# Output projection of the second attention: bias-and-residual add moved from VectorE to a ScalarE copy and a GpSimd add

## Chip, cores, metric

One core of one Trainium2 chip runs the whole kernel in one launch. The metric is device time in microseconds (us), the median of several runs; lower is better. Engines are named as the profile names them: PE is TensorE (PEld its weight loads), DVE is VectorE, ACT is ScalarE, POOL is GpSimd, SP is SyncE, which issues most DMAs.

## What is computed

Two transformer blocks over 32 batches of 256 tokens with 256 features. The first has a correlation attention and a mixture of 8 experts (top 1), the second a masked attention with 16 heads and a quantised gated feed-forward network.

```python
x = x + L0_xattn(layernorm(x), ctx)        # one vector per batch, from correlations over all batches
x = x + L0_ffn(layernorm(x))               # top-1 of 8 experts
x = x + L1_xattn(layernorm(x), ctx, mask)  # softmax(q k^T / 4) v, then @ Wo.T + bo
x = x + L1_ffn(layernorm(x))               # act-quant, gate/up, act-quant, down
```

What matters here is the end of the third line, `x4 = x3 + (attention @ Wo.T + bo)`, and the start of the fourth, the layer norm of x4 and the quantisation of its result.

## The kernel before

A first phase (about the first 340 us) builds the correlation attention's output from all batches. Then a software pipeline runs all the rest, batch by batch, with about a dozen batches in flight at different depths, so that an engine works in turn on jobs of several batches.

The order on each engine is written by a table. `AT` gives each job a tick, `LATER[engine]` an offset to it on that engine, `CHUNKS` the number and distance of its chunks; one batch is 128 ticks. `pipeline(name, work)` sorts all (tick, batch, chunk) and calls `work` in that order, and each engine executes its stream strictly in this order, waiting on semaphores in front of an instruction where its input or its buffer isn't ready.

The jobs around the change, for one batch b:

- `norm`, `norm_T`: attention output divided by its sums on DVE (L1114, L1120), transposed by PE (L1283), copied by ACT to `otn` (L854).
- `o`: PE multiplies `otn` by `wo` into a bank of PSUM (L1290, the left half of `mx_pair`; semaphore `op_ready`). DVE then adds PSUM and `x3` into `x4` (L1127; `x4_made`). `x3` holds the residual with the bias `bo` already added by POOL (L712).
- `ln_c`: DVE takes statistics of `x4` (L897, L900, L902, L903; two of each of the first two).
- `absmax`: POOL forms the reciprocal standard deviation (L659, L661), ACT normalises `x4` into `on` (L795), DVE takes the absolute maximum per token (L1133) and small scales (L1135 to L1141).
- `quant`, `quant_T`: ACT scales and rounds (L858), DVE subtracts the rounding constant (L1146, `xq`), PE transposes, ACT copies (L863), and `gate_up` of this batch can start.

On DVE the table puts `o` at tick 629 of its batch, `ln_c` at 630, then `v` of batch b+2, `absmax`, the second `down` of batch b-1, `quant`, `k` of batch b+3 (L1080), and the first of eight `max` chunks of batch b+2 (L1102, row maxima of the attention scores, 128x1024 each). These eight, with the eight `gate_up` chunks (L1153) among them, fill the next part of the period; PE makes the scores for them (L1367).

On POOL the order around that point is `mask` of batch b+3 (L696 and L699, both behind a DMA of the mask), the standard deviation of `xn_a` of batch b+11 (L659, L661), then, in every fourth batch, eight indirect DMAs (`scatter`, L676), the first of which stands ahead of the standard deviation of `absmax`. On ACT the order is `norm_T`, one `exp`, `tile_T`, `route` (L806), then `h_T` (L886), another `exp` (L844), then `absmax`.

The entries `"o": -25` for ACT and `"o": 4` for POOL stand in `LATER` already, with no job of theirs behind them. With them the places of `o` would be tick 625 on ACT (after `route`, ahead of `h_T`) and 654 on POOL (after the standard deviation of `xn_a`, ahead of the first `scatter` and of the standard deviation of `absmax`).

Of the kernel before, what the change touches and what calls it, by code (L numbers as in the profile page):

```python
# [10 lines left out]
ALU = mybir.AluOpType  # L11
ACT = mybir.ActivationFunctionType
# [56 lines left out]
        "o": -25, "down": 6, "tile_T": 9, "route": -1,  # L69
    },  # L70
    "dve": {
        "o": -21,
        "k": -36, "norm": -12, "ln_a": -116, "quant": 8, "k_split": 1, "ln_c": -10, "ln_b": 7, "max_T": 33, "v": -7,
        "down": 11, "h_quant": 10, "absmax": -7, "xT_a": 5, "h_max": -8, "gate_up": -4, "max": 4, "tile_T": 11,
        "mask": -80, "gate": -58, "expert": 39, "sort": -73, "route": -6, "combine": 16,
# [19 lines left out]
BANKS = {  # L95
    "norm": [2, 1], "norm_T": [1], "o": [1], "quant_T": [2], "gate_up": [0, 2], "h_T": [1, 0], "down": [3, 3],
    "max_T": [3], "xT_b": [0], "q": [0], "v": [2], "xT_a": [1], "route": [0], "sort": [3], "tile_T": [2],
    "k": [0], "max": [1, 3],
}
# [35 lines left out]
def after(eng, sem, b, k=1, each=1):  # L135

    if b.exists:
        eng.wait_ge(sem, each * b.n + k)
# [12 lines left out]
def landed(eng, sems, b, each):  # L151

    if b.exists:
        eng.wait_ge(sems[b.par], b.turn() * each)
# [32 lines left out]
def build(nc, x, ctxT, mask, wq0, bq0, wout_r, bout, rwT, rb, ewT, eb, wqT, bq, wkT, bk, wvT, bv,  # L187
          woT, bo, wgT, wuT, wdT, out):
    with ExitStack() as ctx:
        def sb(name, shape, dt=F32):  # L190
            return ctx.enter_context(nc.sbuf_tensor(name, shape, dt))

        def sem(name):
            return ctx.enter_context(nc.semaphore(name))

        def sems(name, n):
            return [sem(f"{name}{i}") for i in range(n)]
# [71 lines left out]
        x3 = sb("x3", [P, 4, T, D])  # L269
        x4 = sb("x4", [P, 2, T, D])  # L270
# [101 lines left out]
        def halves(b):  # L372
            return b[:, :].rearrange("p (a c) -> p a c", a=2)


        consts = sem("consts")
        early_ld, raw_ld, w_ld = sem("early_ld"), sem("raw_ld"), sem("w_ld")
        z_made = sem("z_made")
        xa_ld, ca_ld = sems("xa_ld", 4), sems("ca_ld", 4)
# [11 lines left out]
        qs_ld, mx_ld, out_st = sems("qs_ld", 2), sems("mx_ld", 2), sems("out_st", 2)  # L391
# [16 lines left out]
        xbt_made, qp_ready, qh_made, ql_made, bo_added = (  # L408
            sem("xbt_made"), sem("qp_ready"), sem("qh_made"), sem("ql_made"), sem("bo_added"))
# [4 lines left out]
        onT_ready, otn_made, op_ready, x4_made = sem("onT_ready"), sem("otn_made"), sem("op_ready"), sem("x4_made")  # L414
# [186 lines left out]
        def _(pool):  # L601
# [55 lines left out]
            def rstd_of(i, b, made):  # L657

                pool.tensor_tensor(rs[:, i], ve[:, i], mhalf[:], ALU.pow).then_inc(rs_pow[i], 1)  # L659
                after(pool, rs_pow[i], b)  # L660
                pool.tensor_tensor(nm[:, i], mneg[:, i], rs[:, i], ALU.mult).then_inc(made, 1)  # L661

            def work(job, c, b):
                if job == "x2":
                    landed(pool, x_ld, b, 32)
                    pool.tensor_tensor(xl[:, b.par], xl[:, b.par], a0[:, b.par].unsqueeze(1).to_broadcast([P, T, D]),
                                       ALU.add).then_inc(x2_made, 1)
                if job == "xn_a":
                    after(pool, lna_var, b)
                    after(pool, xna_made, b.ago(1))  # L670
                    rstd_of(0, b, lna_rstd)
                if job == "scatter" and b.quad == FOUR - 1:
                    if c == 0:
                        pool.wait_ge(slots_made, b.four + 1)
                        after(pool, tT_ready, b.ago(2 * FOUR), 2, 2)
                    pool.indirect_dma_start(out=xs_d[b.four % 2],  # L676
                                            out_offset=bass.IndirectOffsetOnAxis(ap=slots[:, b.four % 3, c:c + 1], axis=0),
                                            in_=xnr[:, (FOUR * b.four + c // T) % XN, c % T], in_offset=None)\
                        .then_inc(sc_dma[b.four % 2], 16)
                if job == "gather":  # L680
                    if c == 0:
                        for i in range(2):
                            pool.wait_ge(ys_st[i], 16 * FOUR * (b.four + 1))
                        after(pool, x3_made, b.ago(2))
                    pool.indirect_dma_start(out=yg[:, b.par, c], out_offset=None, in_=ys_d[b.four % 2],
                                            in_offset=bass.IndirectOffsetOnAxis(ap=slots[:, b.four % 3, T * b.quad + c:T * b.quad + c + 1], axis=0))\
                        .then_inc(yg_ld[b.par], 16)
                if job == "gate_up":

                    part_ = hid[:, c // 4, (c % 4) * 256:(c % 4) * 256 + 256]  # L690
                    after8(pool, t1_made, b, c + 1)
                    pool.tensor_tensor(part_, part_, t1[:, c % 2], ALU.mult).then_inc(hid_made, 1)  # L692
                if job == "mask":
                    pool.wait_ge(m_ld, b.n * 16 + 16)
                    after(pool, kf_made, b.ago(1))
                    pool.tensor_scalar(m01[:], mk[:], 0, 0.5, ALU.is_equal, ALU.is_lt).then_inc(m01_made, 1)  # L696
                    after(pool, m01_made, b)
                    landed(pool, ks_ld, b.ago(1), 128)
                    pool.tensor_scalar(mbias, mk[96:98], 0, nbig[96:98, 0:1], ALU.is_equal, ALU.mult).then_inc(mb_made, 1)  # L699
                    after(pool, mb_made, b)  # L700
                if job == "k_split":
                    after(pool, kh_made, b)
                    after(pool, kf_made, b)
                    landed(pool, q_wr, last_q(b), 32)
                    pool.tensor_tensor(pl[:], pf[:], ph[:].bitcast(F32), ALU.subtract).then_inc(kl_made, 1)  # L705
                if job == "xn_b":
                    after(pool, lnb_var, b)
                    after(pool, xnb_made, b.ago(1))
                    rstd_of(1, b, lnb_rstd)
                if job == "q":  # L710
                    after(pool, xnb_made, b)
                    pool.tensor_tensor(x3[:, b.quad], x3[:, b.quad], bo_r[:].unsqueeze(1).to_broadcast([P, T, D]),  # L712
                                       ALU.add).then_inc(bo_added, 1)
                if job == "q_split":
                    after(pool, qh_made, b)
                    landed(pool, k_wr, last_k(b), 32)
                    pool.tensor_tensor(pl[:], pf[:], ph[:].bitcast(F32), ALU.subtract).then_inc(ql_made, 1)  # L717
                if job == "absmax":
                    after(pool, lnc_var, b)
                    after(pool, lnc_made, b.ago(1))  # L720
                    rstd_of(2, b, lnc_rstd)
# [5 lines left out]
        def _(act):  # L727
# [49 lines left out]
            def work(job, c, b):  # L777
                shared = shared_bank(job, c)
# [72 lines left out]
                if job == "norm_T":  # L851
                    after(act, onT_ready, b)
                    after(act, op_ready, b.ago(1))
                    act.activation(otn[:], halves(shared), ACT.Copy).then_inc(otn_made, 1)  # L854
                if job == "quant":
                    after4(act, qchain, b, 3)
                    for t in range(T):
                        ins = act.activation(on[:, t], on[:, t], ACT.Identity, bias=magic[:], scale=sc[:, t:t + 1])  # L858
                    ins.then_inc(xqa_made, 1)
# [33 lines left out]
        def _(dve):  # L893
# [103 lines left out]
            def work(job, c, b):  # L997
                shared = shared_bank(job, c)
# [109 lines left out]
                if job == "norm":  # L1108
# [11 lines left out]
                        ins = dve.tensor_tensor(on[:, t, r * P:(r + 1) * P].rearrange("p (g j c) -> p g j c", g=4, j=2), heads[:, :, r, :, 0:DH],  # L1120
                                                rcs[:, :, r].unsqueeze(3).to_broadcast([P, 4, 2, DH]), ALU.mult)
                    ins.then_inc(on_made[t], 1)
                if job == "o":
                    after(dve, op_ready, b)
                    after(dve, bo_added, b)
                    landed(dve, out_st, b.ago(2), 16)
                    dve.tensor_tensor(x4[:, b.par], halves(shared), x3[:, b.quad], ALU.add).then_inc(x4_made, 1)  # L1127
                if job == "ln_c":
                    after(dve, x4_made, b)
                    stats(x4[:, b.par], 2, lnc_st, lnc_var, b, b.fours)  # L1130
# [53 lines left out]
        def _(pe):  # L1184
# [77 lines left out]
            def use(bank_name, reader, value):  # L1262
                if bank_name in last:
                    pe.wait_ge(*last[bank_name])
                last[bank_name] = reader, value

            def work(job, c, b):
                shared = shared_bank(job, c)
# [15 lines left out]
                    ins.then_inc(onT_ready, 1)  # L1284
                if job == "o":
                    after(pe, otn_made, b)
                    use(BANKS[job][0], x4_made, b.n + 1)
                    for t in range(T):
                        for k in range(KT):
                            ins = pe.matmul(shared[:, t * D:(t + 1) * D], otn[:, k, t * P:(t + 1) * P], wo[:, k], start=(k == 0), stop=(k == KT - 1))  # L1290
                    ins.then_inc(op_ready, 1)
# [202 lines left out]
```

## Time and profile before

| | value |
|---|---|
| time, median of 3 runs | 1576.04 us (1575.37 to 1585.87) |
| the profiled execution | 1575.37 us, span of its instructions 1573.6 us |
| share of the span: PE, DVE, ACT, POOL | 81%, 70%, 61%, 43% |
| mean granted clock of PE | 0.906 of full |
| first to last `o` add on DVE (L1127) | 345.9 to 1541.7 us, 32 of them |

The span less than the time by 1.8 us is what lies outside the instructions. From 345.9 to 1541.7 us the pipeline makes 31 steps of 38.6 us on average. Until about 1200 us the jobs that lead (layer norm and routing of batch b+10 or b+11) are in the mix, afterwards they have run out.

### The profile page before, as it was taken

The numbers are of one execution on the slowest core, as the hardware profiler recorded it, in microseconds if no ns is written. First come the engines' busy times: TensorE is split into PE (matmuls) and PEld (weight loads), VectorE is DVE, ScalarE is ACT, GpSimd is POOL, SyncE is SP. The second block draws the span as 40 slices with busy tenths as digits, with TensorE's granted clock in tenths as the row PEclk, the third lists the DMA queues.
The fourth block names the chain that finished last, engine by engine and source line by source line (L and its number), as shares of the span: only waits on it lengthen the run. The fifth ranks groups of instructions, "written<-read, shape, count | busy, mean of one in ns | idle before, by whom it ended". The sixth has DMA issues, their size and how long they took to land. (4 is left out here: it accounts for less than half of the span.)

```text
span 1573.6 us, 29935 instructions
## 1 busy us (share of the span) xinstructions
PE 1270.3 (81%) x9486; PEld 877.4 (56%) x9486; DVE 1099.3 (70%) x3076; ACT 960.2 (61%) x1846; POOL 682.9 (43%) x854
## 2 busy tenths in 40 slices
PE   4962365789899978998999799979998999888875
PEld 3851353556566646665666566656665666555543
DVE  4753332457787878887888788878877777777754
ACT  1221222256777667776777677767776777777674
POOL 2312424235644454445454544464445444444321
PEclk8985576789999989998999899989998999999896
DMA  7771354444454444444444344534443444333200
GB/s 267 228 252 53 102 164 156 140 142 135 146 155 146 135 139 150 151 141 144 155 153 143 126 148 157 157 124 155 152 138 120 148 136 133 110 102 120 66 9 14
DMA packets 169174, 216.84 MB, mean 138 GB/s; under 512 B 19002, under 2 KB 157628, under 8 KB 162492
## 3 DMA queue, kind: packets, MB, share of 16 engines
q1 hardware_dynamic: 162876, 198.15, 40.4%
q0 software_dynamic: 6144, 16.79, 3.1%
q8 instruction: 79, 1.29, 0.3%
q14 instruction: 75, 0.61, 0.1%
HBM read 133.33 MB, written 79.43 MB: 135 GB/s over the span
## 5 line engine op out<-in xcount | busy, mean ns | idle before, releaser
L1102 DVE TENSOR_REDUCE mx<-mx_pair 128x4 f32<-128x1024 f32 x256 | 312.8, 1222 | 78.5 <-PE mx_pair L1367 47.3
L692 POOL TENSOR_TENSOR hid<-hid,t 128x256 f32<-128x256 f32 x256 | 195.6, 774 | 247.0 <-DVE t L1153 246.1
L844 ACT ACTIVATE pt<-ex_pair 128x1024 f32<-128x1024 f32 x256 | 262.3, 1024 | 13.8 <-PE ex_pair L1312 13.8
L1367 PE MATMUL mx_pair<-ks,qs 62*128 62x256 f32 x1024 | 136.5, 343 | 73.1 <-DVE mx L1102 53.0
L1367 PEld LDWEIGHTS mx_pair<-ks,qs 62*128 62x128 f32 x1024 | 87.0, 200 | 152.4 <-DVE mx L1102 116.2
L1328 PE MATMUL bank<-pt,va 128*32 128x256 f32 x2048 | 170.6, 406 | 0.0
L869 ACT ACTIVATE hid<-bank 128x256 f32<-128x256 f32 x256 | 99.0, 387 | 108.6 <-PE bank L1338 97.0
L1312 PE MATMUL ex_pair<-qs,ks 64*128 64x256 f32 x1024 | 134.2, 342 | 15.0 <-ACT pt L844 9.8
L1440 PE MATMUL bank<-ew,xst 128*128 x480 | 126.5, 408 | 9.2 <-ACT xst L813 5.5
L1153 DVE SCALAR_TENSOR_TENSOR t<-th,bank 128x256 f32<-128x256 f32 x256 | 106.8, 417 | 36.6 <-ACT th L875 26.9
L1312 PEld LDWEIGHTS ex_pair<-qs,ks 64*128 64x128 f32 x1024 | 80.4, 194 | 87.3 <-issue 56.4
L1338 PE MATMUL bank<-wg,xqt 128*128 128x256 bf16 x512 | 106.9, 293 | 18.9 <-ACT xqt L863 10.0
L875 ACT ACTIVATE th<-bank,small 128x256 f32<-128x256 f32 x256 | 121.7, 475 | 0.0
L705 POOL TENSOR_TENSOR pl<-pf,ph 128x512 fp32r<-128x512 f32 x32 | 40.7, 1272 | 167.3 <-ACT ph L818 167.2
L1440 PEld LDWEIGHTS bank<-ew,xst 128*128 128x128 f32 x480 | 93.8, 202 | 31.3 <-issue 18.7
L659 POOL TENSOR_TENSOR rs<-ve,mhalf 128x2 f32<-128x2 f32 x96 | 68.7, 716 | 90.9 <-DVE ve L903 86.6
L1338 PE MATMUL bank<-wu,xqt 128*128 128x256 bf16 x512 | 105.5, 290 | 0.0
L897 DVE BATCH_NORM_STATS2 bn<-x 128x6 f32<-128x256 f32 x192 | 72.1, 418 | 25.5 <-DMA x<-in_x 23.3
L717 POOL TENSOR_TENSOR pl<-pf,ph 128x512 fp32r<-128x512 f32 x32 | 40.9, 1278 | 102.7 <-ACT ph L829 102.7
L880 ACT ACTIVATE hid<-hid,magic,small 128x1024 f32<-128x1024 f32 x64 | 79.8, 1247 | 7.2 <-DVE small L1165 7.1
L1158 DVE TENSOR_REDUCE small<-hid 128x1 f32<-128x1024 f32 x64 | 77.6, 1212 | 4.3 <-POOL hid L692 4.3
L676 POOL DMA_INDIRECT xs_d<-xnr,slots x64 | 63.2, 987 | 33.8 <-issue 20.7
(212 smaller groups left out, 2739.1 us busy)
## 6 DMA issues: line engine op xcount, KB each, us to landing
ks<-ksplit_d SPq DMA_DIRECT2D x192, 128.0 KB
qs<-qsplit_d SPq DMA_DIRECT2D x192, 128.0 KB, 3.1
ys_d<-ys SPq DMA_DIRECT2D x56, 256.0 KB
xs<-xs_d SPq DMA_DIRECT2D x24, 512.0 KB
x<-in_x SPq DMA_DIRECT2D x32, 256.0 KB, 3.6
va<-in_ctxT SPq DMA_DIRECT2D x32, 256.0 KB, 3.4
xl<-in_x SPq DMA_DIRECT2D x32, 256.0 KB
x_d<-xl SPq DMA_DIRECT2D x32, 256.0 KB, 5.3
```

Source lines behind the costliest of these rows:

```text
L692: pool.tensor_tensor(part_, part_, t1[:, c % 2], ALU.mult).then_inc(hid_made, 1)
L844: act.activation(pt[:, slot:slot + 2].rearrange("p i a c -> p (i a c)"), ex_pair[:, :], ACT.Exp).then_inc(ex_made[u % 2], 1)
L869: act.activation(hid[:, c // 4, (c % 4) * 256:(c % 4) * 256 + 256], shared[:, 256:512], ACT.Copy)
L875: act.activation(th[:, c % 2], shared[:, 0:256], ACT.Tanh, scale=ts_[:, c // 4:c // 4 + 1])\
L880: act.activation(hid[:, t], hid[:, t], ACT.Identity, bias=magic[:], scale=hf[:, t:t + 1])\
L1102: dve.tensor_reduce(mx[:, t].rearrange("p (r g j) -> p r g j", r=2, j=2)[:, :, g], mx_pair[:, :].rearrange("p (r j s) -> p r j s", r=2, j= ...
L1153: dve.scalar_tensor_tensor(out=t1[:, c % 2], in0=th[:, c % 2], scalar=1.0, in1=shared[:, 0:256], op0=ALU.add, op1=ALU.mult).then_inc(t1_ma ...
L1312: ins = pe.matmul(cbanks[r][:, j * S:(j + 1) * S], ks[par][rows, 2 * g + j, key * P:(key + 1) * P], qs[par][rows, 2 * g + j, :], start=Tru ...
L1328: ins = pe.matmul(obank[32 * i:32 * i + 32, 0:S], va[:, par, key, h * 32:h * 32 + 32], pt[:, (2 * u + r) % 4, j], start=(key == 0), stop=( ...
L1338: ins = pe.matmul(shared[:, i * 256:(i + 1) * 256], xqt[:, k, t * P:(t + 1) * P], w[:, k, n * 256:(n + 1) * 256], start=(k == 0), stop=(k ...
L1367: ins = pe.matmul(shared_bank(job, r)[:, j * S:(j + 1) * S], qs[par][rows, 2 * g + j, t * P:(t + 1) * P], ks[par][rows, 2 * g + j, :], sta ...
L1440: ins = pe.matmul(ybank[:, n * D:(n + 1) * D], xst[:, c, n, k], ew[:, k, bass.ds(at, D)], start=(k == 0), stop=(k == KT - 1))
```

## The change

The add on DVE is taken out. ACT copies the projection's result from PSUM into `x4` and raises a new semaphore `o_out`; POOL then adds `x3` to `x4` in place and raises `x4_made`. The wait for the store of batch b-2 out of the same `x4` buffer moves to ACT, the wait for the bias to POOL. PE's next use of that bank of PSUM waits for `o_out` instead of `x4_made`. The offset of `o` on DVE is dropped from the table, with the job.

```diff
     "dve": {
-        "o": -21,
@@
+        o_out = sem("o_out")
@@ POOL
+                if job == "o":
+                    after(pool, o_out, b)
+                    after(pool, bo_added, b)
+                    pool.tensor_tensor(x4[:, b.par], x4[:, b.par], x3[:, b.quad], ALU.add).then_inc(x4_made, 1)
@@ ACT
+                if job == "o":
+                    after(act, op_ready, b)
+                    landed(act, out_st, b.ago(2), 16)
+                    act.activation(x4[:, b.par], halves(shared), ACT.Copy).then_inc(o_out, 1)
@@ DVE
-                if job == "o":
-                    after(dve, op_ready, b)
-                    after(dve, bo_added, b)
-                    landed(dve, out_st, b.ago(2), 16)
-                    dve.tensor_tensor(x4[:, b.par], halves(shared), x3[:, b.quad], ALU.add).then_inc(x4_made, 1)
@@ PE
-                    use(BANKS[job][0], x4_made, b.n + 1)
+                    use(BANKS[job][0], o_out, b.n + 1)
```

## Rows read from the trace of the kernel before

**Rows 1.** The page, part 1: busy us and share of the span, each engine.

```profile
PE 1270.3 (81%) x9486; PEld 877.4 (56%) x9486; DVE 1099.3 (70%) x3076; ACT 960.2 (61%) x1846; POOL 682.9 (43%) x854
```

**Rows 2.** Busy time by stretch: bounds, length, busy us by engine, clock, DMA share, GB/s.

```profile
1112.47:1131.33 18.86, 16.03 (x144) 9.37 (x145) 16.54 (x30) 13.75 (x28) 9.85 (x12) 1.00 0.46 143
1131.33:1150.00 18.67, 18.33 (x136) 14.54 (x138) 14.08 (x54) 14.12 (x29) 8.31 (x10) 1.00 0.45 137
```

**Rows 3.** Timeline of DVE, one batch: start, us, instruction, idle before and its releaser.

```profile
1102.55 0.69 DVE L1127 TENSOR_TENSOR x<-mx_pair,x 128x512 f32<-128x512 f32 x1
...
1104.35 0.16 DVE L903 TENSOR_SCALAR ve<-mv 128x2 f32<-128x2 f32 x1
...
1108.69 0.69 DVE L1133 TENSOR_REDUCE small<-on 128x2 f32<-128x512 f32 x1 [2.05 <-ACT on L795]
...
1110.95 0.43 DVE L1146 TENSOR_SCALAR xq<-on 128x512 bf16<-128x512 f32 x1 [0.39 <-ACT on L858]
...
1113.01 1.23 DVE L1102 TENSOR_REDUCE mx<-mx_pair 128x4 f32<-128x1024 f32 x1 [0.81 <-PE mx_pair L1367]
```

**Rows 4.** Timeline of PE, the same batch.

```profile
1100.62 1.89 PE L1290 MATMUL mx_pair<-wo,otn 128*128 128x256 f32 x8
...
1112.47 0.50 PE L1367 MATMUL mx_pair<-ks,qs 62*128 62x256 f32 x4 [0.74 <-DMA qs<-qsplit_d]
```

**Rows 5.** Timeline of ACT, the same batch.

```profile
1101.89 0.20 ACT L806 ACTIVATION_READ_ACCUMULATOR elg<-lg,ntop 128x1 f32 x1
1104.10 1.02 ACT L886 ACTIVATE hqt<-bank 128x1024 bf16<-128x1024 bf16 x1 [2.01 <-PE bank L1347]
...
1107.57 1.09 ACT L795 ACTIVATE on<-x,nm,rs 128x256 f32<-128x256 f32 x2 [1.53 <-POOL nm L661]
```

**Rows 6.** Timeline of POOL, the same batch.

```profile
1103.16 1.10 POOL L696 TENSOR_SCALAR m<-mk 128x256 f32<-128x256 int32 x1 [3.47 <-DMA mk<-in_mask]
...
1106.42 0.19 POOL L661 TENSOR_TENSOR nm<-mneg,rs 128x2 f32<-128x2 f32 x1
1106.57 0.69 POOL L659 TENSOR_TENSOR rs<-ve,mhalf 128x2 f32<-128x2 f32 x1
...
1113.40 1.26 POOL L705 TENSOR_TENSOR pl<-pf,ph 128x512 fp32r<-128x512 f32 x1 [5.87 <-ACT ph L818]
```

**Rows 7.** Groups by line: count, busy us, mean ns, idle before.

```profile
L712 POOL TENSOR_TENSOR x<-x,bo_r 128x512 f32<-128x512 f32 x32 | 41.1, 1283 | 0.5
...
L854 ACT ACTIVATE otn<-mx_pair 128x512 f32<-128x512 f32 x32 | 19.1, 597 | 8.8 <-PE mx_pair L1283 7.3
```

**Rows 8.** Timelines of POOL and DVE, the batches with the latest and earliest POOL.

```profile
669.61 0.19 POOL L661 TENSOR_TENSOR nm<-mneg,rs 128x2 f32<-128x2 f32 x1
...
675.83 1.22 DVE L1102 TENSOR_REDUCE mx<-mx_pair 128x4 f32<-128x1024 f32 x1 [0.48 <-PE mx_pair L1367]
...
1143.48 0.19 POOL L661 TENSOR_TENSOR nm<-mneg,rs 128x2 f32<-128x2 f32 x1
...
1150.77 1.21 DVE L1102 TENSOR_REDUCE mx<-mx_pair 128x4 f32<-128x1024 f32 x1
```

**Rows 9.** Timeline of POOL, a batch with scatter.

```profile
864.62 0.20 POOL L661 TENSOR_TENSOR nm<-mneg,rs 128x2 f32<-128x2 f32 x1
865.35 1.10 POOL L676 DMA_INDIRECT xs_d<-xnr,slots  x1 [0.53 <-DVE slots L1055]
866.81 0.72 POOL L659 TENSOR_TENSOR rs<-ve,mhalf 128x2 f32<-128x2 f32 x1 [0.37 <-issue]
```

**Rows 10.** Timelines of POOL and DVE, two batches after 1200 us.

```profile
1222.88 1.15 POOL L699 TENSOR_SCALAR narrow<-mk,nbig 2x256 fp32r<-2x256 int32 x1
...
1231.68 1.22 DVE L1102 TENSOR_REDUCE mx<-mx_pair 128x4 f32<-128x1024 f32 x1
...
1405.45 1.15 POOL L699 TENSOR_SCALAR narrow<-mk,nbig 2x256 fp32r<-2x256 int32 x1
...
1412.50 1.21 DVE L1102 TENSOR_REDUCE mx<-mx_pair 128x4 f32<-128x1024 f32 x1
```

**Rows 11.** Busy time by stretch, as in rows 2, two stretches late in the span.

```profile
1389.48:1392.89 3.41, 1.62 (x13) 1.07 (x10) 3.34 (x9) 1.49 (x4) 2.00 (x4) 0.84 0.70 197
1392.89:1396.30 3.41, 3.37 (x27) 1.55 (x24) 3.31 (x9) 3.27 (x7) 1.24 (x2) 0.66 0.05 9
```

## The prediction

> **What bounds the kernel now.** I read the page first for the shares [rows 1]: no engine fills the span, PE comes nearest, and DVE, from which the change takes work, is second. An average says little of a pipeline, so I then read busy time by stretch inside one period of the pipeline, with its ends at the places where the wait changes hands [rows 2]. From the first `max` chunk to the transposes of the maxima (18.86 us) DVE is busy 16.54 us and PE waits for it in between; in the 18.67 us after that PE is busy 18.33 us and DVE 14.08. The reader is to see two halves that hand over to each other: the first goes at DVE's pace, the second at PE's. A microsecond taken from DVE is worth something in the first half only. The add that moves stands in the second.
>
> Third I read the timelines of the four engines around the add, in one of the sixteen ordinary batches (those before 1200 us without `scatter`) [rows 3 to 6]. PE ends the projection at 1102.51, DVE adds at 1102.55 and has the variance at 1104.51. POOL turns it into the scale from 1106.57 on, because until then it is held by `mask`, whose DMA landed at 1103.16, and by the standard deviation of `xn_a`, done at 1106.61. ACT normalises at 1107.57, DVE idles 2.05 us for it, reduces at 1108.69, quantises at 1110.95 and starts the first `max` at 1113.01, 0.81 us of it spent on PE. So this chain, and not DVE's load, already decides when DVE's half of the period begins, and there is only 0.81 us of room in it.
>
> **What the change removes.** 32 adds of 0.69 us on DVE, 22 us in all [rows 3]. In an ordinary batch it ends just as PE's projection ends, so nothing earlier gets faster. DVE comes to `ln_c` at once and waits there for `x4_made`. Behind `ln_c` on DVE stand `v`, `absmax`, `down`, `quant`, `k` and `max`; ACT waits for `absmax` and `k`, PE for `quant` and for each `max`, and POOL for `k` by way of ACT.
>
> **What it adds on ACT.** One copy of 128x512 out of PSUM. The nearest row is the copy of the same shape from the same bank, 0.597 us [rows 7]. ACT is through with `route` at 1102.09 and idle 2.01 us ahead of `h_T` [rows 5], so the copy runs from 1102.5 to about 1103.15 under that cover and costs nothing; without cover it would be 32 x 0.6 = 19 us. The bank of PSUM comes free at 1103.15 instead of 1103.24, and PE's next product into it is the first `max` product at 1112.47 [rows 4], so the changed `use` is worth nothing either way. The store of batch b-2, for which ACT now waits, is that for which DVE waited without any idle time in rows 3; behind the wait stand `h_T` and `exp`, and I take it at zero.
>
> **What it adds on POOL.** One add of 128x512 with both inputs in SBUF. The row of the same shape is the bias add, 1.283 us [rows 7]. It can't start when ACT is done at 1103.15: it stands behind `mask` and `xn_a`, which end at 1106.61 [rows 6]. Behind it stand the first `scatter` and the standard deviation of `absmax`, then `k_split`, ahead of which POOL idles 5.87 us, so that later POOL work is covered.
>
> The Trainium skill, "GPSIMD Engine Reference", introduction, says that GpSimd is the wrong place for ordinary elementwise arithmetic, VectorE being about twice as fast. The rows give 1.283 against 0.69, a factor of 1.86. By the rule (an estimate, 2 x 0.69 = 1.38) the sum below would be some 3 us larger. The sum goes by the row.
>
> **The chain after the change, step by step.** In the ordinary batch: POOL free 1106.61; add 1.28; `ln_c` on DVE, from the end of the old add to the end of the variance (1103.24 to 1104.51), 1.27; POOL's scale up to ACT's start (1106.57 to 1107.57), 1.00; ACT to DVE's maximum (1107.57 to 1108.69), 1.12; maximum to quantise (1108.69 to 1110.95), 2.26; quantise to first `max` without the 0.81 spent on PE, 1.25. Together POOL free + 8.18 = 1114.79, where it is 1113.01 now: +1.8. What was parallel (variance taken while POOL was still at `mask`) becomes serial behind it.
>
> - The sixteen ordinary batches differ in when POOL is free, because the mask's DMA lands at different times. The latest is free at 669.80: 677.98 against 675.83, +2.15. The earliest at 1143.67: 1151.85 against 1150.77, +1.1 [rows 8]. I take 1.5, a little under the middle: 16 x 1.5 = 24 us.
> - The six batches with `scatter`: DVE comes to the add four microseconds after PE, because of the sorting, and POOL is free at 864.82. The add ends at 866.1, the scale can start once `ln_c` has run, at 867.4, against 866.81 [rows 9]: 0.5 to 0.6 each, 3 us.
> - The seven batches after 1200 us that still have a mask: no `xn_a`, POOL free at the end of `mask`. For the first of them it is 1224.03: 1232.21 against 1231.68, +0.5. For one of the last it is 1406.60: 1414.78 against 1412.50, +2.3 [rows 10]. PE's expert products run out among them and leave the chain more exposed. I take 0.5 for three and 1.75, between the ends, for four: 8.5 us.
> - The last three have a free POOL: ACT and POOL take 0.60 + 1.28 where DVE took 0.69, less what was waited for anyway, about 0.8 each: 2.5 us.
>
> Sum 38 us.
>
> **How much of it reaches the end.** DVE idles 2.3 us in its half and PE 0.3 us in its half [rows 2]. Most of DVE's 2.3 are round trips through PE and can't be won back. If they all could, nearly all would be absorbed; if none, 38 stay. A gain isn't excluded on principle, so the lower bound of the edit is the 22 us of DVE work, taken off. I take nine tenths of 38, 34 us. The profiled execution took 1575.37 us (span 1573.6 and 1.8 around it), the median of the runs is 0.7 above it. Forecast: 1575.4 + 34 = 1609 us, 2% above the median.
>
> **Rivals.**
> 1. *DVE's relief counts (faster).* The 22 us come off if `x4` is ready by the time the old add ended, 1103.24. POOL would have to start at 1101.96, before PE's end at 1102.51 [rows 3, 4]. It decides only where DVE comes late: with `scatter` DVE is late by four microseconds, yet even there POOL is free only at 864.82 [rows 9]. Result 1575.4 - 22 = 1553 us. Against it is every ordinary batch.
> 2. *The stall is absorbed.* DVE's added wait replaces the 1.4 us that it waits elsewhere (2.3 us idle in rows 2), and PE, fed ahead, makes it up. Then 0 to 0.3 us remain in each of the 32, 1575 to 1585, I say 1580. For it: DVE has 30% idle time over the span [rows 1]. Against it: each half has one engine nearly full [rows 2].
> 3. *PE's clock falls.* The late first `max` opens gaps on PE. In one stretch PE was busy 1.62 of 3.41 us and the granted clock then showed 0.66, between its two levels of 1.2 and 2.4 GHz, while PE needed 3.37 us of the next 3.41 [rows 11]. At half the clock that stretch does what 1.7 us would do at full clock, so up to 1.7 us in each of the 16 ordinary and 7 late batches, 39 us, is the upper end; it falls in DVE's half, where PE has 2.8 us of idle time as cover [rows 2], and thus 0 is the lower. With half of it: 1609 + 20 = 1629 us. For it: PE already waited 0.74 us ahead of the first `max` product [rows 4], and the change widens that place. Against it: the cover.
>
> **How the numbers follow.** My forecast gets 0.68, rival 1 0.05, rival 2 0.15, rival 3 0.12. The range reaches from just above rival 2 to just beyond rival 3, 1586 to 1632; below it lie rival 1 and most of rival 2. About 1% is what a measurement of this kernel can tell from no change, here 1560 to 1592. Faster by more than that is rival 1 with a little for the unforeseen, 0.07. Within it is rival 2, less what of it ends lower, 0.14. Slower is the rest, 0.79.
>
> **What would show it.** In the profile after: the DVE group at `ln_c` (the statistics of x) should have an idle time before it released by POOL, 3 to 5 us in an ordinary batch and about 100 us in all; DVE's wait for ACT ahead of the maximum should stay near 2 us; POOL's new add should take 1.28 us and start right behind the 0.19 us instruction of `xn_a`, not behind ACT's copy; ACT's copy should take 0.60 us and delay no `h_T`. The step from one batch's statistics to the next should grow by about 1.4 us in ordinary batches and least in those with `scatter`. I am wrong if POOL's add starts early (the mask lands sooner), if the step in ordinary batches stays at its old length although DVE waits at `ln_c`, or if the clock is down in most periods.

## The result and the profile after

The changed kernel takes 1632.9 us in the median (1622.6 to 1641.4, 4 runs), against 1575.7 us (4 runs) for the kernel before on the same chip: ratio 1.0365, 95% interval 1.0324 to 1.0407. The direction was forecast. The size was not: 57 us more, where 34 were forecast, and just outside the range that ended at 1632. All 21 executions of the changed kernel that are on record lie between 1622.6 and 1642.8 us, with a median of 1637.4.

A ratio is formed from the fast executions of the two kernels (one of 2295 us and one of 6188 us, of the two kernels of the fourth experiment, are not among them), so it can differ a little from the quotient of the medians beside it.

The page of the changed kernel, part 1:

```profile
span 1631.4 us, 29997 instructions
PE 1299.2 (80%) x9486; PEld 889.7 (55%) x9486; DVE 1074.0 (66%) x3044; ACT 979.0 (60%) x1878; POOL 722.7 (44%) x886
```

Against [rows 1] DVE has 25 us less to do (the 22 us of adds among it), ACT 19 more and POOL 40 more, as costed. PE has 29 us more busy time with the same 9486 instructions: they took longer. That is the first sign of a cost that the sum of the forecast did not contain.

Groups by line of the changed kernel, from 345 to 1600 us:

```profile
L905 DVE BATCH_NORM_STATS2 bn<-x 128x6 f32<-128x256 f32 x121 | 45.4, 416 | 139.9 <-POOL x L696 139.9
...
L696 POOL TENSOR_TENSOR x<-x 128x512 f32<-128x512 f32 x32 | 40.5, 1267 | 20.1 <-ACT x L862 19.4
...
L799 ACT ACTIVATE on<-x,nm,rs 128x256 f32<-128x256 f32 x62 | 33.8, 592 | 106.0 <-POOL nm L661 106.0
```

DVE idles 140 us ahead of the statistics of x4, for POOL's add; about 100 were forecast. POOL's add idles for ACT's copy three times only, in the last three batches (19.4 us): in the 29 others it is not late input that holds it, but its place in POOL's order.

The same ordinary batch in the timelines of the four engines; PE's projection ends at 637.38. POOL:

```profile
638.21 1.10 POOL L700 TENSOR_SCALAR m<-mk 128x256 f32<-128x256 int32 x1 [3.65 <-DMA mk<-in_mask]
639.41 1.15 POOL L703 TENSOR_SCALAR narrow<-mk,nbig 2x256 fp32r<-2x256 int32 x1
640.64 0.72 POOL L659 TENSOR_TENSOR rs<-ve,mhalf 128x2 f32<-128x2 f32 x1
641.44 0.19 POOL L661 TENSOR_TENSOR nm<-mneg,rs 128x2 f32<-128x2 f32 x1
641.59 1.27 POOL L696 TENSOR_TENSOR x<-x 128x512 f32<-128x512 f32 x1
644.21 0.71 POOL L659 TENSOR_TENSOR rs<-ve,mhalf 128x2 f32<-128x2 f32 x1 [1.35 <-DVE ve L911]
```

ACT:

```profile
637.41 0.60 ACT L862 ACTIVATE x<-mx_pair 128x512 f32<-128x512 f32 x1 [0.46 <-PE mx_pair L1293]
638.97 1.02 ACT L894 ACTIVATE hqt<-bank 128x1024 bf16<-128x1024 bf16 x1 [0.96 <-PE bank L1350]
...
645.23 1.09 ACT L799 ACTIVATE on<-x,nm,rs 128x256 f32<-128x256 f32 x2 [4.32 <-POOL nm L661]
```

DVE:

```profile
642.89 0.75 DVE L905 BATCH_NORM_STATS2 bn<-x 128x6 f32<-128x256 f32 x2 [5.47 <-POOL x L696]
...
646.35 0.69 DVE L1136 TENSOR_REDUCE small<-on 128x2 f32<-128x512 f32 x1 [1.56 <-ACT on L799]
...
648.60 0.43 DVE L1149 TENSOR_SCALAR xq<-on 128x512 bf16<-128x512 f32 x1 [0.38 <-ACT on L866]
...
649.73 1.21 DVE L1110 TENSOR_REDUCE mx<-mx_pair 128x4 f32<-128x1024 f32 x1
```

Each step of the forecast chain is there: the copy at once and covered (ACT idles 0.96 us after it), the add right behind `xn_a` at 641.59, the variance behind the add, and the first `max` at 649.73. POOL was free at 641.63, and 641.63 + 8.18 = 649.81. The chain was right to a tenth of a microsecond, and not in this batch alone: from POOL free to the first `max` it is 8.08 to 8.10 us in the sixteen ordinary batches and 8.23 or 8.24 in the seven late ones.

PE in the same batch:

```profile
647.55 0.50 PE L1315 MATMUL ex_pair<-qs,ks 64*128 64x256 f32 x4 [1.40 <-ACT pt L848]
648.36 0.50 PE L1370 MATMUL mx_pair<-ks,qs 62*128 62x256 f32 x4 [0.31 <-DVE x L1180]
648.80 0.64 PE L1331 MATMUL bank<-pt,va 128*32 128x256 f32 x8
649.37 0.54 PE L1301 MATMUL bank<-identb,xq 128*128 128x128 bf16 x4
651.09 0.80 PE L1370 MATMUL mx_pair<-ks,qs 62*128 62x256 f32 x4 [1.18 <-DVE mx L1110]
```

and busy time by stretch (bounds, length, busy us of PE, PEld, DVE, ACT, POOL, granted clock, DMA share, GB/s):

```profile
641.00:646.15 5.15, 5.15 (x35) 3.53 (x33) 1.86 (x8) 0.93 (x2) 2.68 (x5) 1.00 0.55 155
646.15:651.09 4.94, 2.05 (x23) 1.09 (x22) 4.26 (x11) 4.94 (x10) 0.04 (x1) 0.84 0.01 2
651.09:657.00 5.91, 5.91 (x36) 3.21 (x36) 3.38 (x5) 3.19 (x8) 3.05 (x3) 0.56 0.49 162
```

The late chain opens three gaps on PE (1.40, 0.31 and 1.18 us, the first for an `exp` that stands behind `absmax` on ACT). Over the ordinary batches PE waits 2.5 us around the first `max`, where it waited 0.95 before. Here PE works 2.05 of 4.94 us. Then the granted clock is 0.56, near the lower of its two levels, 1.2 GHz: the four `max` products at 651.09 take 0.80 us where the same four take 0.50 at 648.36. For six microseconds it is PE, busy all the time at half speed, that holds DVE's half of the period. Busy time over DVE's whole half, in this batch and in the next ordinary one:

```profile
649.73:669.43 19.70, 16.93 (x130) 9.61 (x129) 16.33 (x31) 14.09 (x28) 9.84 (x12) 0.83 0.44 138
691.46:709.27 17.81, 14.61 (x130) 8.67 (x129) 16.44 (x31) 14.00 (x28) 9.86 (x12) 1.00 0.48 143
```

The instructions are the same; the clock is 0.83 in one and 1.00 in the other, and the half is 1.9 us longer.

From such timeline rows of all batches one can add up where the 57.8 us between the two spans (1631.4 less 1573.6) lie. I cut each period at three events: end of PE's projection, start of the first `max` on DVE (L1102 before, L1110 after), start of the transposes of the maxima on PE, end of the next projection. Figures are after less before, summed over the batches of a kind:

| | projection to first `max` (the chain) | first `max` to maxima transposed (DVE's half) | the rest (PE's half) |
|---|---|---|---|
| 16 ordinary batches | +28.4 | +11.7 | -0.8 |
| 6 with `scatter` | +3.5 | -2.8 | 0.0 |
| 7 late | +10.3 | +4.8 | +2.6 |

42.2 us is the chain, 13.7 the DVE half that has grown, 1.7 PE's half, and 0.2 what lies ahead of the first projection and behind that of the 30th batch. With `scatter` DVE's half varies from batch to batch in either kernel (21.0 to 24.1 us before, 20.7 to 24.4 after), so the -2.8 of six batches says little. In ordinary batches (the first of the sixteen left out) DVE's half is 18.82 us in the mean instead of 18.05. It comes in two kinds: in 9 of the 15 it is 18.7 to 19.8 us, in the others 17.8. Before, one of the 15 was above 18.6. The granted clock over DVE's half tells the two kinds apart: 0.83 to 0.91 in each of the nine, 1.00 in each of the six, and 0.83 in the one of before.

### The profile page after: what moved, and what is told of

Same layout as the page of the kernel before. It is cut to its first block and busy times, and to the rows that moved or that the text cites. A ratio compares the mean times of both kernels' runs of the same rounds, so it can differ in the third digit from the quotient of the medians.

```text
span 1631.4 us, 29997 instructions
## 1 busy us (share of the span) xinstructions
PE 1299.2 (80%) x9486; PEld 889.7 (55%) x9486; DVE 1074.0 (66%) x3044; ACT 979.0 (60%) x1878; POOL 722.7 (44%) x886
## 5 line engine op out<-in xcount | busy, mean ns | idle before, releaser
L1110 DVE TENSOR_REDUCE mx<-mx_pair 128x4 f32<-128x1024 f32 x256 | 312.5, 1221 | 79.4 <-PE mx_pair L1370 55.2
L848 ACT ACTIVATE pt<-ex_pair 128x1024 f32<-128x1024 f32 x256 | 261.6, 1022 | 11.5 <-PE ex_pair L1315 11.5
L1370 PE MATMUL mx_pair<-ks,qs 62*128 62x256 f32 x1024 | 144.8, 361 | 85.4 <-DVE mx L1110 61.8
L1370 PEld LDWEIGHTS mx_pair<-ks,qs 62*128 62x128 f32 x1024 | 93.1, 213 | 170.8 <-DVE mx L1110 121.5
L1331 PE MATMUL bank<-pt,va 128*32 128x256 f32 x2048 | 178.7, 423 | 0.0
L1315 PE MATMUL ex_pair<-qs,ks 64*128 64x256 f32 x1024 | 138.7, 352 | 40.4 <-ACT pt L848 33.9
L1315 PEld LDWEIGHTS ex_pair<-qs,ks 64*128 64x128 f32 x1024 | 83.7, 202 | 116.4 <-issue 52.2
L1341 PE MATMUL bank<-wg,xqt 128*128 128x256 bf16 x512 | 111.3, 303 | 13.5 <-issue 6.0
L1341 PE MATMUL bank<-wu,xqt 128*128 128x256 bf16 x512 | 110.5, 302 | 0.0
L799 ACT ACTIVATE on<-x,nm,rs 128x256 f32<-128x256 f32 x64 | 34.9, 592 | 108.8 <-POOL nm L661 108.8
```

The lines of the kernel that those rows point to most:

```text
L848: act.activation(pt[:, slot:slot + 2].rearrange("p i a c -> p (i a c)"), ex_pair[:, :], ACT.Exp).then_inc(ex_made[u % 2], 1)
L1110: dve.tensor_reduce(mx[:, t].rearrange("p (r g j) -> p r g j", r=2, j=2)[:, :, g], mx_pair[:, :].rearrange("p (r j s) -> p r j s", r=2, j= ...
L1315: ins = pe.matmul(cbanks[r][:, j * S:(j + 1) * S], ks[par][rows, 2 * g + j, key * P:(key + 1) * P], qs[par][rows, 2 * g + j, :], start=Tru ...
L1331: ins = pe.matmul(obank[32 * i:32 * i + 32, 0:S], va[:, par, key, h * 32:h * 32 + 32], pt[:, (2 * u + r) % 4, j], start=(key == 0), stop=( ...
L1341: ins = pe.matmul(shared[:, i * 256:(i + 1) * 256], xqt[:, k, t * P:(t + 1) * P], w[:, k, n * 256:(n + 1) * 256], start=(k == 0), stop=(k ...
L1370: ins = pe.matmul(shared_bank(job, r)[:, j * S:(j + 1) * S], qs[par][rows, 2 * g + j, t * P:(t + 1) * P], ks[par][rows, 2 * g + j, :], sta ...
```

## The experiments

Theory Q: the chain's loss comes from the place of the add in POOL's order, behind two jobs that wait for the mask's DMA. Theory C: the rest is PE at its lower clock after the gaps. The rivals are that any hand-over through a second engine costs it, that POOL's load or the slow add costs it, and that DVE's longer half has other reasons than the clock. A ratio is always to the kernel before, run on the same chip in the same job.

### The copy on ACT kept, the add back on DVE

```diff
     "dve": {
+        "o": -21,
@@ POOL
-                if job == "o":
-                    ...
-                    pool.tensor_tensor(x4[:, b.par], x4[:, b.par], x3[:, b.quad], ALU.add).then_inc(x4_made, 1)
@@ DVE, ahead of ln_c
+                if job == "o":
+                    after(dve, o_out, b)
+                    after(dve, bo_added, b)
+                    dve.tensor_tensor(x4[:, b.par], x4[:, b.par], x3[:, b.quad], ALU.add).then_inc(x4_made, 1)
```

> ScalarE copies PSUM into x4 as in the changed kernel, but VectorE adds x3 in SBUF (128x512, about 0.7 us), ahead of ln_c as before; nothing new on GpSimd. Theory Q (the loss comes from the add standing behind mask and xn_a in GpSimd's queue): x4 is ready about 0.65 us later than before, which hides behind GpSimd's mask in ordinary batches; about 1581 us, 5 above before. Theory H (the hand-over through two engines costs, whichever they are): at least 1 us in each of 32 batches, 1610 us or more.

Measured: 1576.2 us, before 1573.9, ratio 0.9999 (0.9963 to 1.0035). Timeline of DVE in an ordinary batch, then of POOL:

```profile
663.36 0.70 DVE L1131 TENSOR_TENSOR x<-x 128x512 f32<-128x512 f32 x1 [0.63 <-ACT x L859]
...
668.63 0.69 DVE L1137 TENSOR_REDUCE small<-on 128x2 f32<-128x512 f32 x1 [1.80 <-ACT on L796]
```

```profile
663.11 1.10 POOL L697 TENSOR_SCALAR m<-mk 128x256 f32<-128x256 int32 x1 [3.23 <-DMA mk<-in_mask]
...
666.50 0.70 POOL L660 TENSOR_TENSOR rs<-ve,mhalf 128x2 f32<-128x2 f32 x1
```

The hand-over from ACT costs DVE 0.63 us of waiting, and it is hidden: POOL isn't free for the scale before 666.50 anyway. The half of the change that puts a copy on ACT is free; the hand-over as such isn't the cause.

### The load on POOL alone

```diff
+        waste = sb("waste", [P, KT, D])
@@ POOL, in the kernel before
+                if job == "o":
+                    pool.tensor_tensor(waste[:], wo[:], wq[:], ALU.add)
```

> The kernel before (add on VectorE), with one additional GpSimd add of 128x512 at the place where the changed kernel has its own, between constant tensors into a buffer nobody reads; VectorE doesn't wait for it. Theory Q: it delays only GpSimd's scale by 1.28 us, about 0.5 us at the first max in ordinary batches and 1 us in four late ones, together 12 us: about 1588 us. Theory L (the load on GpSimd is the cost): near 1630 us.

Measured: 1589.5 us, before 1573.9, ratio 1.0103 (1.0060 to 1.0146). About 16 us where theory Q said 12, and far from 57. In the profiled execution (1582.6 us, the shortest of the four) the first `max` of the 16 ordinary batches comes 7.3 us later in all, where 8 were expected. POOL's own work costs something, because the scale of `absmax` stands behind it, but it isn't the bulk.

### The add ahead of mask in POOL's order

```diff
     "pool": {
-        "o": 4, ...
+        "o": -5, ...
```

> The changed kernel with one entry of the order table altered: GpSimd's add at tick offset -5 instead of 4, so that it runs ahead of mask and xn_a. Theory Q: the add starts at 0.65 us after PE's projection and not at about 3.8; mask and xn_a end up to 1.28 us later than before; the first max shifts by about 0.5 us in ordinary batches: about 1590 us. Theory L (GpSimd's 1.28 us of additional work cost the same wherever they stand): stays at about 1630 us.

Measured: 1609.4 us, before 1573.9, ratio 1.0220 (1.0192 to 1.0248). Better by 1.4% of the time before, so the place matters, but 20 us short of the gain expected. POOL's timeline in an ordinary batch:

```profile
669.83 1.27 POOL L696 TENSOR_TENSOR x<-x 128x512 f32<-128x512 f32 x1 [3.52 <-ACT x L862]
671.07 1.10 POOL L700 TENSOR_SCALAR m<-mk 128x256 f32<-128x256 int32 x1
672.27 1.15 POOL L703 TENSOR_SCALAR narrow<-mk,nbig 2x256 fp32r<-2x256 int32 x1
...
674.46 0.69 POOL L659 TENSOR_TENSOR rs<-ve,mhalf 128x2 f32<-128x2 f32 x1
```

The add does start at 0.7 us after the projection, but the mask, now behind it, holds the scale until 674.46, 5.3 us after it. Over the 15 ordinary batches the first `max` is 11.3 us later than before and DVE's half 9.8 us longer. The expectation put the first term at 0.5 us a batch where it is 0.75; the second, PE's clock, it left out. It is the clock here too: in the six of the 15 batches with a half of 19.1 to 21.1 us the granted clock over it is 0.76 to 0.91, in the nine others (17.8 us) it is 1.00.

### The mask behind the scale, in both kernels

```diff
@@ pipeline()
+                if name == "pool" and job == "mask" and n % FOUR:
+                    tick += 21
```

The mask keeps its place in the periods with `scatter`. In the changed kernel:

> The changed kernel, with GpSimd's mask moved from ahead of the add to behind the scale of absmax, except in batches with scatter. Theory Q (the add waits for a queue that waits for the mask's DMA): the add starts 0.65 us after PE's projection, variance is there at 3.3, ACT normalises at 4.3 instead of 7.4; ordinary batches are back at the length of before, late ones lose up to 0.7 us, the batches with scatter as in the changed kernel: about 1580 us. Rival (handing the sum through ACT and GpSimd costs its 1.2 us more in any order): 32 x 1.2 = 38 us above the kernel before, about 1613 us.

Measured: 1583.9 us, before 1577.4, ratio 1.0036 (1.0010 to 1.0062). POOL's timeline in an ordinary batch whose projection ends at 659.42:

```profile
660.13 1.27 POOL L698 TENSOR_TENSOR x<-x 128x512 f32<-128x512 f32 x1 [1.96 <-ACT x L864]
662.76 0.70 POOL L661 TENSOR_TENSOR rs<-ve,mhalf 128x2 f32<-128x2 f32 x1 [1.36 <-DVE ve L913]
663.54 0.20 POOL L663 TENSOR_TENSOR nm<-mneg,rs 128x2 f32<-128x2 f32 x1
663.71 1.10 POOL L702 TENSOR_SCALAR m<-mk 128x256 f32<-128x256 int32 x1
```

The scale is ready 4.3 us after the projection, where the changed kernel has it at 7.4 on average. With the same copy and the same slow add, one move in POOL's order takes back nearly all of the loss. In this order the copy and the add on POOL cost 0.4% (0.1 to 0.6).

In the kernel before:

> The kernel before (add on VectorE) with the same move of GpSimd's mask behind the scale of absmax. If the mask in front of the scale costs something already, as the chain of the ordinary batches says (ACT could normalise at 3.4 us after PE's projection instead of 4.5, the first max at 9.6 instead of 10.2 on average): about 8 us faster, 1566 us. Rival (the first max is bound by PE and the q loads anyway): same time, 1574 us.

Measured: 1579.3 us, before 1577.4, ratio 1.0004 (0.9976 to 1.0032). My expectation failed. DVE's timeline in an ordinary batch whose projection ends at 666.82:

```profile
671.35 0.69 DVE L1135 TENSOR_REDUCE small<-on 128x2 f32<-128x512 f32 x1 [0.41 <-ACT on L797]
...
673.90 0.49 DVE L1179 SCALAR_TENSOR_TENSOR x<-mx_pair,small,x 128x256 f32<-128x256 f32 x1 [1.08 <-PE mx_pair L1356]
675.25 0.43 DVE L1148 TENSOR_SCALAR xq<-on 128x512 bf16<-128x512 f32 x1 [0.86 <-ACT on L860]
```

The maximum comes early, at 4.5 us, but DVE then waits for PE's `down` product, and quantises at 8.4 us, as in the batch of [rows 3]. Over the 15 ordinary batches the first `max` comes at 10.1 us after the projection, where it came at 10.2. The chain ends at whichever is later, POOL or PE; before the change the two were nearly level, so pulling one forward brings nothing. That is the rival that the expectation named.

### The add cut short

```diff
-                    pool.tensor_tensor(x4[:, b.par], x4[:, b.par], x3[:, b.quad], ALU.add).then_inc(x4_made, 1)
+                    pool.tensor_tensor(x4[:, b.par, :, 0:2], x4[:, b.par, :, 0:2], x3[:, b.quad, :, 0:2], ALU.add).then_inc(x4_made, 1)
```

> The changed kernel with GpSimd's add cut to the first two columns of each row (the residual is left out in the others), at its old place in GpSimd's queue: about 0.2 us instead of 1.28. It splits the loss between the length of the add and its place. Theory Q (place first): 1.1 us per batch come off in ordinary and late batches, about 28 us: 1603 to 1608 us, still some 30 above the kernel before. Rival (the length of GpSimd's add is most of the loss): 1585 us or less.

Measured: 1598.9 us, before 1577.4, ratio 1.0135 (1.0086 to 1.0184), a little below what was expected. The kernel leaves the residual out in all but the first two columns of each row. The add takes 0.21 us at its old place, and of the 57 us about 21 remain: those come with the place in POOL's order and what became serial behind it, not with the length of the add. In its profiled execution the chain of the 15 ordinary batches is 10.1 us longer than before instead of 26.6, and DVE's half only 0.8 us instead of 11.5. Shortening the add removed most of the clock's part too: PE waits 1.6 us around the first `max` of an ordinary batch, where it waits 2.5 in the changed kernel, and the clock is below 1.00 in DVE's half of two of the 15.

### The gaps on PE filled, twice

In the changed kernel, products of constants into free banks, whose results are overwritten:

```diff
@@ PE
+            def fill(at):
+                if at in last:
+                    pe.wait_ge(*last[at])
+                for i in range(4):
+                    pe.matmul(shared_banks[at][:, 0:256], wq[:, 0, 0:P], wk[:, 0], start=True, stop=True)
@@
+                if job == "exp" and c == 3 and b.n:
+                    fill(1)
+                if job == "max" and c == 1:
+                    fill(0)
```

> The changed kernel with idle work on PE in the two gaps that opened: four additional products 128x128 by 128x256 (fp32, about 0.95 us together) ahead of the fourth exp product and four ahead of the second max product, into banks of PSUM that are free then; their results are overwritten. Theory C (part of the loss is PE at half clock after the gaps): the half-speed stretches after the first max go away in ordinary batches, the first-max-to-maxima-transposed stretch is 17.8 us everywhere instead of 19.7 in every second batch, time falls by about 15 us to about 1617, mean clock back above 0.9. Rival (the longer stretches are round trips, not clock): no gain, or slower than 1633 us through the additional PE work.

Measured: 1641.6 us, before 1573.9, ratio 1.0413 (1.0381 to 1.0445). Slower still, though the mean clock rose from 0.889 to 0.926. PE's timeline shows why:

```profile
853.22 1.89 PE L1274 MATMUL mx_pair<-wk,wq 128*128 128x256 f32 x8
855.04 0.51 PE L1325 MATMUL ex_pair<-qs,ks 64*128 64x256 f32 x4
855.38 0.40 PE L1380 MATMUL mx_pair<-ks,qs 62*128 62x256 f32 x4
855.71 0.64 PE L1341 MATMUL bank<-pt,va 128*32 128x256 f32 x8
856.28 0.40 PE L1311 MATMUL bank<-identb,xq 128*128 128x128 bf16 x4
856.63 1.99 PE L1274 MATMUL bank<-wk,wq 128*128 128x256 f32 x8
```

Four fp32 products are recorded as eight and take 1.9 us, twice what I had put down, and longer than the gaps. DVE's half was 18.5 us in 12 of the 15 ordinary batches and 18.8 or 19.0 in the others, at a clock of 1.00 in all: no longer of two kinds, but pushed by the filling itself. This run alone proves nothing. The second has `range(2)` in place of `range(4)`:

> As the kernel with filled PE gaps, with half the additional work: two products ahead of the fourth exp product and two ahead of the second max product. The first filling measured 1.9 us per place, longer than the gaps of 1.2 to 1.4 us, and thus pushed the second max by about 0.7 us in each batch; half of it, 0.95 us, fits. Theory C (PE's half clock after the gaps is part of the loss): the stretch from first max to the transposed maxima is 17.8 us in every ordinary batch instead of 18.8 on average, and time is about 15 us below the changed kernel's, 1617 us. Rival (not the clock): the stretch keeps its mean of 18.8 us and time stays at 1633 us.

Measured: 1618.2 us, before 1577.4, ratio 1.0248 (1.0205 to 1.0291), against 1.0365 (1.0324 to 1.0407) for the changed kernel. The intervals don't touch. Adding work to the busiest engine made the kernel faster by 1.2% of the time before. The same places of the period as in the changed kernel, in an ordinary batch:

```profile
679.00:684.20 5.20, 4.27 (x34) 2.57 (x32) 4.65 (x12) 5.18 (x10) 0.43 (x1) 1.00 0.17 36
684.20:690.10 5.90, 5.17 (x51) 2.84 (x50) 5.06 (x7) 4.35 (x9) 4.41 (x5) 1.00 0.81 255
```

PE is busy 4.27 of 5.20 us and the clock stays at 1.00 (2.4 GHz); the stretch behind does 51 instructions in 5.90 us, where it was 36 in 5.91. In the profiled executions the chain is as late as in the changed kernel (25.7 us over the 15 ordinary batches, against 26.6), while DVE's half is back at 17.9 us in the mean, 18.4 at most, with the clock at 1.00 in each. So the filling left the chain's part as it was and took away the clock's.

## Why the prediction was wrong

By its own steps:

- *What bounds the kernel, two halves that hand over*: held. Of the chain's 38.7 us in ordinary and late batches, 0.8 at most was won back, in PE's half.
- *DVE's 22 us are worth nothing where they are taken*: held. DVE waits 140 us at that place instead.
- *ACT's copy is covered*: held, 0.60 us, and `h_T` comes 0.96 us after it. The first experiment shows it by itself.
- *POOL's add starts behind mask and `xn_a`, 1.28 us*: held, 1.267 us, and it was held by its input three times in 32.
- *Chain = POOL free + 8.18*: held to 0.1 us. Most terms made of it were a little small. For ordinary batches I took 1.5, "a little under the middle", and they measured 1.78 (28.4 us in place of 24); late ones 10.3 instead of 8.5; those with `scatter` 3.5 against 3. Together 42.2 us up to the first `max`, where 35.5 were put down for the same batches; the last three batches took 0.4 in place of 2.5. The formula wasn't at fault: put on all sixteen ordinary batches of the kernel before it gives 24.7 us. But in the changed kernel POOL came free 3.85 us after the projection on average, and 3.53 before. Why it came free later is open.
- *Nine tenths of it reach the end*: wrong. DVE's 2.3 us of idle time in its half [rows 2] are round trips through PE, as the text itself said, and there was no reason to take a tenth off. With the gaps half filled, where the clock plays no part in the ordinary batches, the chain's delay adds up to 41.6 us over the 29 batches, and from the first projection to the thirtieth the kernel takes 41.4 us more than before.
- *PE's clock as a rival with 0.12*: this is the step that failed. It was no alternative to the chain but a term on top of it, and followed from it: the chain's delay opens the gaps. It costs about 14 us of the profiled 57.8 (DVE's half). The half filled kernel puts it at 14.7 us between medians (1632.9 and 1618.2, of different jobs) and at 18 by the ratios. The rival's own price, 20 us on top of the sum, was near; had I put half of it into the sum, as its cover suggested, 38 + 10 would have given 1623. The cover that spoke against it was the 2.8 us that PE idles in DVE's half, and it was not enough: in 9 of 15 ordinary batches the clock was down and the half was 0.9 to 2 us longer than the 17.8 of the others. The prediction had named this among the signs of being wrong.
- *Rivals 1 and 2* (relief, absorption) did not show.

Added up: the forecast took 34.2 us and the profiled spans differ by 57.8. Of the 23.6 between them 13.7 are DVE's half, 4.6 the terms of the chain (42.6 against 38), 3.8 the tenth that was taken off and 1.7 PE's half, less 0.2 ahead of the first projection.

So the mechanism was right, its terms added up to less than they measured, and a consequence of it was treated as unlikely that could have been read from [rows 4] and [rows 11] together: PE already waited 0.74 us ahead of the first `max` product, and PE had been seen to slow down after a stretch in which it was half idle.

What stays open is why DVE's half is of the long kind in some ordinary batches and the short kind in others with gaps of the same size (1.25, 0.31 and 1.33 us in a batch of the changed kernel in which it took 17.8 us). A later first `max` makes the long kind likelier: of the nine batches in which it comes more than 11.8 us after the projection eight are long, of the six others one. But with the add ahead of the mask it comes at 10.84 or 10.85 us in eleven of the 15 batches, behind the same 1.6 us of gaps, and four of these are of the long kind. No run here settles what in the gaps' timing decides it.

## What to carry to other kernels

Before moving work to an idle engine, look not at its load but at what stands ahead of the new place in its order, and what that waits for: here the share of 43% said nothing, and a DMA in front of the add decided. If an operation joins a chain, count everything that was parallel to its old place and is serial at the new one. And when a delay opens gaps on PE, put the slower clock into the sum as a term that comes with the delay. Its size is uncertain: over 15 ordinary batches DVE's half grew by 11.5 us in the changed kernel, 9.8 with the add ahead of the mask and 0.8 with the short add, whose chain was late by about as much (10.1 us against 11.3).

## What the runs showed that I had not expected

- More work on the busiest engine made the kernel faster: 0.95 us of products in each of two gaps brought the ratio from 1.0365 to 1.0248, twice as much made it 1.0413.
- A 128x128 by 128x256 fp32 product is recorded as two instructions, four of them taking 1.9 us at the full clock.
- Two jobs swapped in one engine's order (mask behind scale) were worth some 50 us in the changed kernel and nothing in the kernel before.
